# Mixture of experts on one Trainium2 core: token rows scattered to expert slots, results scattered back per tile

## The chip, the cores and the metric

The kernel runs on one core of one Trainium2 chip. The core has five engines that run their own instruction streams and meet at semaphores: TensorE (PE in the profile; PEld is its weight load), VectorE (DVE), ScalarE (ACT), GpSimd (POOL) and SyncE (SP), which here only starts DMA transfers. POOL starts DMAs too, the indirect ones: those whose rows in DRAM are picked by a list of indices. All transfers share 16 DMA engines. The metric is the device time of one execution in microseconds (us).

## The reference

The input is 2048 tokens of 128 values. Six blocks follow one another, each added to its input x:

```python
x = x + 0.5 * L0_ffn(layernorm(x))    # m1: 8 experts, 1 per token
x = x +       L0_attn(layernorm(x))   # a1: 8 heads of 32
x = x + 0.5 * L0_ffn(layernorm(x))    # m2
x = x + 0.5 * L1_ffn(layernorm(x))    # m3: 32 experts, 4 per token
x = x +       L1_attn(layernorm(x))   # a2: 16 heads of 8
x = x + 0.5 * L1_ffn(layernorm(x))    # m4
```

The change concerns the two `L1_ffn`, which compute for the rows `flat` of tokens:

```python
scores = softmax(flat @ router_w.T + router_bias)
topk_scores, topk_idx = top_k(scores, 4)
topk_scores = topk_scores / clip(topk_scores.sum(-1), 1e-12)
h = silu(flat @ gate_w[e].T) * (flat @ up_w[e].T)          # for each expert e
expert_out = h @ down_w[e].T
out = sum over the 4 chosen e of topk_score[e] * expert_out[e]
out = out + silu(flat @ sgate_w.T) * (flat @ sup_w.T) @ sdown_w.T
```

The last line is the shared feed-forward, which every token passes.

## The kernel before

The tokens lie in SBUF as 16 tiles of 128 (`x_sb`, and normed `xn`), and stages handle them as 4 chunks of 4 tiles. A stage is a block with one function per engine; at its end all engines meet, and the next block starts. In the profile a tile's name begins with its stage: `m4r` is the routing of m4, `m4d` its dispatch, `m4e` its experts, `m4g` the buffers of its gathers; `a2q` is the stage in which m3's results are added and the queries, keys and values of a2 are made, `a1s` and `a2s` are the attention scores, `fin` is the last stage.

A mixture m3 or m4 goes like this. 2048 tokens x 4 experts are 8192 rows, sorted by expert into slots. Each expert's slots are filled up to whole tiles of 128, which makes at most 96 tiles, handled as 24 groups of 4.

- Routing (`routing_phase`): a serial chain on VectorE from the logits to `place[p, k, t]`, the slot of choice k of token t*128+p, and `expert_row`, the expert of each tile. At its end `place` is split into lane and tile (lines 1237 to 1240). SP stores the normed rows to DRAM (`xn_dram`).
- Dispatch (`dispatch_phase`): the shared feed-forward, 16 steps of gate, up and down, and interleaved with it the `Inverse`: 16 steps in which VectorE makes one-hot matrices of lanes and tiles (lines 1333 and 1336) and TensorE multiplies them (line 1347), so that `token_at[lane, tile]` is the token of a slot. Only then (line 1341) POOL starts with the gathers (`Gathers.units`, line 1274), one indirect DMA of 128 rows per tile, from `xn_dram` into `x_places` in SBUF. 28 of 96 gathers are issued in this stage (`GROUPS_AHEAD = 7`).
- Experts (`swiglu_experts_phase`): POOL issues the other 68 gathers. SP copies a group of gathered tiles into a ring of 4 (`bring`, line 1285). TensorE transposes the four tiles, multiplies by gate and up, then by down; VectorE copies the four tiles' weights out of the resident table (line 1628) and makes the product of gate and up; ScalarE copies the transposed rows, makes the SiLU and copies the outputs to `y` (line 1603). SP stores `y` to `y_by_expert` in DRAM (line 1519), one store per group, from two buffers.
- Combine (`Combine`): in the next stage (`a2q` or `fin`) POOL gathers the rows of `y_by_expert` by `place`, 64 indirect DMAs into a ring of 16 (line 655), and VectorE adds each, times its routing weight, to `x_sb` (line 665). In `a2q`, `stream_phase` pipelines this by chunk with the norm, the projection and the rotation (lines 932 to 941); its rotation tables are loaded by SP at the start (line 959). In `fin` SP stores each chunk of `x_sb` to the output once it is added (line 1049).

The scores stage `a1s` runs 8 heads one after another. POOL there only fills constants and copies the values of a head, `copy_v` (line 354): for heads 0 and 1 at once, for head h + 2 when head h is done. TensorE waits for that copy at the start of a head's last product.

## Time and profile before

| | us |
|---|---|
| three runs, median (lowest to highest) | 2300.54 (2296.96 to 2300.95) |
| the profiled execution, time | 2301.09 |
| the profiled execution, span from first to last instruction | 2299.2 |
| busy in it: TensorE / VectorE / ScalarE / POOL | 1780.1 / 1447.6 / 1107.0 / 424.2 |
| m3, from its dispatch to the start of `a2q` | 969.4 to 1154.4 |
| `a2q` | 1154.4 to 1259.4 |
| m4: dispatch, then experts | 2028.6 to 2099.8, to 2213.4 |
| `fin` | 2213.4 to 2299.2 |

The times in the profile count from the first instruction. "Busy" counts instructions that do work; waits at semaphores are idle time, and the profile names what ended them. In rows of the timeline a name in brackets behind an instruction is that: the idle time before it and its releaser; "issue" is time in which the engine waited for nothing that the profile shows. PEclk is the granted clock of TensorE, as a share of full speed.

### The profile page before, as it was taken

The numbers are of one execution on the slowest core, as the hardware profiler recorded it, in microseconds if no ns is written. First come the engines' busy times: TensorE is split into PE (matmuls) and PEld (weight loads), VectorE is DVE, ScalarE is ACT, GpSimd is POOL, SyncE is SP. The second block draws the span as 40 slices with busy tenths as digits, with TensorE's granted clock in tenths as the row PEclk, the third lists the DMA queues.
The fourth block names the chain that finished last, engine by engine and source line by source line (L and its number), as shares of the span: only waits on it lengthen the run. The fifth ranks groups of instructions, "written<-read, shape, count | busy, mean of one in ns | idle before, by whom it ended". The sixth has DMA issues, their size and how long they took to land. (4 is left out here: it accounts for less than half of the span.)

```text
span 2299.2 us, 35505 instructions
## 1 busy us (share of the span) xinstructions
PE 1780.1 (77%) x10196; PEld 786.8 (34%) x10196; DVE 1447.6 (63%) x2554; ACT 1107.0 (48%) x2198; POOL 424.2 (18%) x488
## 2 busy tenths in 40 slices
PE   3977999999999587378613599999999998567730
PEld 3952222222222487248611022222222222335630
DVE  5446666666661444756345989999999994474422
ACT  1532355555566243114201078888888888412310
POOL 1231000000000022147464200000000000017736
PEclk9987799999999798598856599999999999788965
DMA  4123011100100111315632110110101010004642
GB/s 179 34 53 96 28 29 29 28 14 14 28 14 1 40 31 32 139 28 173 121 99 62 21 32 17 26 23 20 29 17 29 21 23 2 19 6 117 149 87 63
DMA packets 87563, 113.39 MB, mean 49 GB/s; under 512 B 16609, under 2 KB 67041, under 8 KB 86706
## 3 DMA queue, kind: packets, MB, share of 16 engines
q1 hardware_dynamic: 74674, 86.12, 12.7%
q0 software_dynamic: 12800, 26.24, 6.3%
q8 instruction: 37, 0.61, 0.1%
q14 instruction: 52, 0.43, 0.1%
HBM read 72.26 MB, written 27.46 MB: 43 GB/s over the span
## 5 line engine op out<-in xcount | busy, mean ns | idle before, releaser
L534 DVE TENSOR_REDUCE a2s_half_max<-a2s_ps_m 128x1 f32<-128x1024 f32 x512 | 597.0, 1218 | 33.5 <-PE a2s_ps_m L382 29.3
L504 ACT ACTIVATE a2s_probs<-a2s_ps_s 128x512 f32<-128x512 f32 x1024 | 534.7, 603 | 169.3 <-PE a2s_ps_s L406 168.3
L534 DVE TENSOR_REDUCE a1s_half_max<-a1s_ps_m 128x1 f32<-128x1024 f32 x256 | 311.5, 1224 | 166.1 <-PE a1s_ps_m L382 165.3
L504 ACT ACTIVATE a1s_probs<-a1s_ps_s 128x512 f32<-128x512 f32 x512 | 294.6, 597 | 249.3 <-PE a1s_ps_s L406 241.0
L406 PE MATMUL a2s_ps_s<-a2s_sq,a2s_sk 64*128 64x512 f16 x1024 | 298.3, 387 | 19.7 <-ACT a2s_probs L504 18.2
L419 PE MATMUL a1s_ps_o<-a1s_probs,a1s_vh 128*64 128x512 f32 x1024 | 277.8, 621 | 0.4 <-ACT a1s_o_sb L510 0.2
L419 PE MATMUL a2s_ps_o<-a2s_probs,a2s_vh 128*32 128x512 f32 x2048 | 274.6, 608 | 0.8 <-ACT a2s_probs L504 0.7
L382 PE MATMUL a2s_ps_m<-a2s_mk,a2s_mq 64*128 64x512 f16 x1024 | 211.7, 402 | 56.8 <-DVE a2s_half_max L534 34.9
L406 PE MATMUL a1s_ps_s<-a1s_sq,a1s_sk 98*128 98x512 f16 x512 | 192.3, 388 | 3.7 <-ACT a1s_probs L504 3.7
L406 PEld LDWEIGHTS a2s_ps_s<-a2s_sq,a2s_sk 64*128 64x128 f16 x1024 | 74.8, 93 | 321.5 <-ACT a2s_probs L504 291.1
L382 PE MATMUL a1s_ps_m<-a1s_mk,a1s_mq 96*128 96x512 f16 x512 | 170.4, 418 | 14.8 <-DMA a1s_mk<-parts_k 8.2
L406 PEld LDWEIGHTS a1s_ps_s<-a1s_sq,a1s_sk 98*128 98x128 f16 x512 | 46.5, 96 | 238.1 <-ACT a1s_probs L504 208.4
L354 POOL COPY a2s_vh<-a_v_all 128x128 f32 (+1 forms) x16 | 4.6, 292 | 610.2 <-PE a2s_ps_o L419 610.2
L382 PEld LDWEIGHTS a2s_ps_m<-a2s_mk,a2s_mq 64*128 64x128 f16 x1024 | 51.1, 95 | 161.1 <-DVE a2s_half_max L534 135.1
L1274 POOL DMA_INDIRECT m4g_x_places<-xn_rows,all_token_at x96 | 92.1, 959 | 65.3 <-DVE all_token_at L1341 32.6
L1274 POOL DMA_INDIRECT m3g_x_places<-xn_rows,all_token_at x96 | 92.0, 959 | 64.9 <-DVE all_token_at L1341 32.6
L419 PEld LDWEIGHTS a1s_ps_o<-a1s_probs,a1s_vh 128*64 128x64 f32 x1024 | 50.9, 135 | 107.8 <-issue 94.6
L354 POOL COPY a1s_vh<-a_v_all 128x512 f32 (+1 forms) x8 | 4.8, 611 | 438.6 <-PE a1s_ps_o L419 438.5
L382 PEld LDWEIGHTS a1s_ps_m<-a1s_mk,a1s_mq 96*128 96x128 f16 x512 | 48.3, 101 | 74.8 <-DVE a1s_half_max L534 39.3
L655 POOL DMA_INDIRECT a2q_got<-y_by_expert,all_place x64 | 61.4, 959 | 47.5 <-POOLq L54 28.3
L655 POOL DMA_INDIRECT fin_got<-y_by_expert,all_place x64 | 60.4, 944 | 46.8 <-PEq L1962 27.6
L419 PEld LDWEIGHTS a2s_ps_o<-a2s_probs,a2s_vh 128*32 128x32 f32 x2048 | 40.5, 108 | 69.1 <-issue 53.7
(488 smaller groups left out, 2285.1 us busy)
## 6 DMA issues: line engine op xcount, KB each, us to landing
all_experts<-in_L_experts SPq DMA_DIRECT2D x1, 6144.0 KB, 20.4
m3g_x_in<-m3g_x_places SPq DMA_DIRECT2D x24, 256.0 KB
y_by_expert<-m3e_y SPq DMA_DIRECT2D x24, 256.0 KB, 3.2
m4g_x_in<-m4g_x_places SPq DMA_DIRECT2D x24, 256.0 KB, 3.2
y_by_expert<-m4e_y SPq DMA_DIRECT2D x24, 256.0 KB
all_experts<-in_L_w SPq DMA_DIRECT2D x1, 4104.0 KB
xn_rows<-all_xn SPq DMA_DIRECT2D x4, 1024.0 KB, 5.1
a2s_mq<-parts_q SPq DMA_DIRECT2D x128, 32.0 KB
```

The lines of the kernel that those rows point to most:

```text
L354: pool.tensor_copy(vh[par][:, :, 0:HD], v_all[:, :, bass.ds(h * HD, HD)]).then_inc(v_in, 1)
L382: last = pe.matmul(ps_m[:, slot, b * BANK:(b + 1) * BANK], mq[of][rows, t * P:(t + 1) * P], mk[of][rows, col:col + BANK], start=True, stop ...
L406: pe.matmul(ps_s[:, q % SBANKS, :], sk[par][rows, kt * P:(kt + 1) * P], sq[par][rows, col:col + BANK], start=True, stop=True).then_inc(s_d ...
L419: last = pe.matmul(ps_o[g * W:(g + 1) * W, :], vh[par][:, kt, :], probs[:, (s * G + g) % SLOTS, :], start=(kt == 0), stop=(kt == NT - 1))
L504: act.activation(probs[:, q % SLOTS, :], ps_s[:, q % SBANKS, :], ACT.Exp, scale=scale).then_inc(exp_done, 1)
L534: dve.reduce_max(half_max[:, of, c // 2, c % 2:c % 2 + 1], ps_m[:, slot, :], AX.X).then_inc(m_used, 1)
L655: pool.indirect_dma_start(self.got[:, n % self.RING, :], None, self.y_dram, bass.IndirectOffsetOnAxis(ap=self.place[:, k, t:t + 1], axis=0))\
L1274: pool.indirect_dma_start(rows, None, self.xn_dram, bass.IndirectOffsetOnAxis(ap=self.token_at[:, t:t + 1], axis=0))\
```

## The change

In m3 and m4 alone (one expert per token in m1 and m2 keeps the old way):

- `rows[p, k, t, 0:130]` holds a token's normed row, and behind it its address `token * 4 + k` as an integer and its routing weight. Four copies on ScalarE, four iotas on POOL and the weight's multiplication write it in the routing stage. The split of `place` and the store of `xn` go.
- Dispatch: the inverse goes. POOL scatters the rows to their slots in DRAM (`x_by_slot`), 64 indirect DMAs of 128 rows of 520 bytes.
- Experts: SP loads each group with a plain DMA, into a ring of 8, once all scatters have landed. ScalarE scales each tile's output by the weight in its rows, 4 instructions instead of 1, into 4 buffers. POOL scatters each tile of outputs to `y_by_token` by the address in the rows: 96 indirect DMAs. The loop over groups is written out.
- The sum (`SumRows`): SP loads the four rows per token with 4 plain DMAs of 1 MB; VectorE adds them in three instructions per chunk.
- Slots that no token fills need an address too. During `a1s` POOL writes zero rows with addresses past the last token into all slots of both mixtures, 12 plain DMAs of 2048 rows. Each stands behind `copy_v(1, 1)` and ahead of `copy_v(2, 0)` in POOL's queue.

```diff
@@ scores_phase, POOL (a1s only)
             copy_v(0, 0)
             copy_v(1, 1)
+            if blanks:
+                pool.memset(blank[:, :, :], 0.0).then_inc(blank_set, 1)
+                pool.wait_ge(blank_set, 1)
+                pool.iota(blank[:, :, D:D + 1].bitcast(I32), pattern=[[P, BLANK], [0, 1]], base=N * L1_MOE.K,
+                          channel_multiplier=1).then_inc(blank_set, 1)
+                pool.wait_ge(blank_set, 2)
+                for x_slots in blanks:
+                    for part in x_slots.rearrange("(j i p) d -> j p i d", i=BLANK, p=P):
+                        pool.dma_start(part, blank[:, :, :]).then_inc(blanked, 16)
...
@@ class SumRows
+    def load(self, sp):
+        for c in range(NC4):
+            sp.dma_start(self.got[:, 4 * c:4 * c + 4, :, :].rearrange("p t k d -> p t (k d)"),
+                         self.y_tok[c * BANK * self.K:(c + 1) * BANK * self.K, :]
+                         .rearrange("(t p k) d -> p t (k d)", p=P, k=self.K)).then_inc(self.row_in[c], 16)
...
+        dve.tensor_tensor(self.pair[:, :, :, :], self.got[:, tiles, 0:2, :], self.got[:, tiles, 2:4, :], ALU.add)\
+           .then_inc(self.added, 1)
+        dve.wait_ge(self.added, 3 * c + 1)
+        dve.tensor_tensor(self.pair[:, :, 0, :], self.pair[:, :, 0, :], self.pair[:, :, 1, :], ALU.add)\
+           .then_inc(self.added, 1)
+        dve.wait_ge(self.added, 3 * c + 2)
+        dve.tensor_tensor(self.x_sb[:, tiles, :], self.x_sb[:, tiles, :], self.pair[:, :, 0, :], ALU.add)\
+           .then_inc(self.added, 1)
...
@@ routing_phase
+            if rows is not None:
+                for k in range(K):
+                    pool.iota(rows[:, k, :, D:D + 1].bitcast(I32), pattern=[[P * K, NT], [0, 1]], base=k,
+                              channel_multiplier=K)
...
                 act.activation(score[:, :, :], logits, ACT.Exp).then_inc(exp_done, 1)
+                for k in range(K):
+                    act.copy(rows[:, k, :, 0:D], xn[:, :, :])
...
@@ class Slots
+    RING = 8
...
+    def scatter(self, pool):
+        for k in range(self.ms.K):
+            for t in range(NT):
+                pool.indirect_dma_start(self.x_slots, bass.IndirectOffsetOnAxis(ap=self.place[:, k, t:t + 1], axis=0),
+                                        self.rows[:, k, t, :], None).then_inc(self.scattered, 16)
+
+    def bring(self, sp, g, stored):
+        if g == 0:
+            sp.wait_ge(self.scattered, 16 * NT * self.ms.K)
+        if g >= self.RING:
+            sp.wait_ge(stored[g % 4], (g - self.RING) // 4 * 64 + 64)
+        sp.dma_start(self.x_in[g % self.RING][:, :, :],
+                     self.x_slots[g * BANK:(g + 1) * BANK, :].rearrange("(i p) d -> p i d", p=P))\
+          .then_inc(self.brought[g % self.RING], 16)
...
@@ dispatch_phase
         def _(pool):
+            if slots:
+                slots.scatter(pool)
+                return
...
-                        inverse.pe(pe, 2 * (n - 1), 2 * n)
...
-                inverse.dve(dve, 2 * n, 2 * n + 2)
...
@@ swiglu_experts_phase, POOL and ScalarE
-            gathers.units(pool, first_units, ms.TILES // gathers.unit, t_done)
+            for g in range(GROUPS):
+                pool.wait_ge(y_copied, g + 3)
+                for i in range(4):
+                    pool.indirect_dma_start(y_tok, bass.IndirectOffsetOnAxis(
+                        ap=slots.x_in[g % slots.RING][:, i, D:D + 1].bitcast(U32), axis=0), y[g % 4][:, i, :], None)\
+                        .then_inc(stored[g % 4], 16)
+            for m in range(4):
+                pool.wait_ge(stored[m], 64 * (GROUPS // 4))
...
-                act.copy(y[par][:, :, :].rearrange("p i d -> p (i d)"), ps_y[:, par, :]).then_inc(y_copied, 1)
+                if g >= 4:
+                    act.wait_ge(stored[g % 4], 64 * (g // 4))
+                for i in range(4):
+                    last = act.activation(y[g % 4][:, i, :], ps_y[:, g % 2, i * P:(i + 1) * P], ACT.Identity,
+                                          scale=slots.x_in[g % slots.RING][:, i, D + 1:DX])
+                last.then_inc(y_copied, 1)
```

## Rows read from the trace of the kernel before

**Rows 1.** Busy us (count) per engine in three stages: dispatch, experts, last combine.

```profile
core 0: us, PE busy (x) PEld busy (x) DVE busy (x) ACT busy (x) POOL busy (x), PEclk, DMA share, GB/s
...
2028.60:2098.00 69.40, 49.58 (x256) 29.79 (x256) 37.23 (x101) 10.84 (x17) 26.97 (x31) 0.92 0.12 27
2102.00:2186.00 84.00, 66.35 (x538) 64.97 (x539) 45.40 (x107) 32.03 (x58) 63.88 (x67) 0.89 0.67 160
2213.00:2299.20 86.20, 0.00 (x0) 0.00 (x0) 22.50 (x64) 0.00 (x0) 60.40 (x64) 0.50 0.23 61
```

**Rows 2.** One line's instructions (L1274), the m4 gathers: durations, first and last start.

```profile
L1274 POOL DMA_INDIRECT m4g_x_places<-xn_rows,all_token_at x96: 938/944/1122, 2061.7 to 2185.6; - x96
```

**Rows 3.** Timeline, end of the m4 routing and start of its dispatch.

```profile
2027.23 0.20 DVE L1237 TENSOR_SCALAR m4r_split_i<-all_place 128x64 uint32<-128x64 uint32 x1
...
2027.67 0.19 DVE L1240 CAST all_tile<-m4r_split_i 128x64 f16<-128x64 uint32 x1
...
2028.64 0.24 POOL L1317 IOTA m4d_iota<- 128x128 f32 x1 [28.54 <-POOLq L1090]
```

**Rows 4.** Timeline, from the m4 dispatch into its experts' first output.

```profile
2095.48 0.94 POOL L1274 DMA_INDIRECT m4g_x_places<-xn_rows,all_token_at  x1 [0.30 <-issue]
2099.83 4.91 SPq L1285 DMA_DIRECT2D m4g_x_in<-m4g_x_places  x6
...
2102.22 1.97 PE L1545 MATMUL m4e_ps_t<-all_ident,m4g_x_in 128*128 128x128 f32 x8 [14.87 <-DMA m4g_x_in<-m4g_x_places]
...
2111.77 0.58 ACT L1603 COPY m4e_y<-m4e_ps_y 128x512 f32<-128x512 f32 x1 [0.30 <-PE m4e_ps_y L1565]
```

**Rows 5.** Timeline, the last output copy of the m4 experts and the first last-combine gather.

```profile
2208.69 0.59 ACT L1603 COPY m4e_y<-m4e_ps_y 128x512 f32<-128x512 f32 x1 [1.09 <-PE m4e_ps_y L1565]
2214.07 0.94 POOL L655 DMA_INDIRECT fin_got<-y_by_expert,all_place  x1 [27.57 <-PEq L1962]
```

**Rows 6.** Timeline, the end of the program.

```profile
2292.73 0.94 POOL L655 DMA_INDIRECT fin_got<-y_by_expert,all_place  x1 [0.30 <-issue]
...
2295.27 0.35 DVE L665 SCALAR_TENSOR_TENSOR all_x<-fin_got,all_weight,all_x 128x128 f32<-128x128 f32 x1 [0.89 <-DMA fin_got<-y_by_expert,all_place]
```

**Rows 7.** DMA issues: destination and source, KB each, median us to landing.

```profile
all_experts<-in_L_experts SPq DMA_DIRECT2D x1, 6144.0 KB, 20.4
...
xn_rows<-all_xn SPq DMA_DIRECT2D x4, 1024.0 KB, 5.1
...
all_x<-in_x SPq DMA_DIRECT2D x4, 256.0 KB, 3.8
```

**Rows 8.** Timeline, start of the stage after the first mixture (a2q).

```profile
1154.43 0.35 SPq L959 DMA_DIRECT2D a2q_table<-in_cos  x1
```

**Rows 9.** Timeline, the last chunk of a2q and the next stage's start.

```profile
1237.63 0.87 DVE L752 BATCH_NORM_STATS2 a2q_stats<-all_x 128x6 f32<-128x128 f32 x4
...
1244.08 1.12 DVE L769 TENSOR_SCALAR all_xn<-all_x,a2q_meanvar,a2q_rstd 128x128 f32<-128x128 f32 x4
...
1250.22 0.69 DVE L932 TENSOR_TENSOR a2q_product<-a2q_ps,a2q_table 128x512 f32<-128x512 f32 x1 [5.02 <-PE a2q_ps L915]
...
1255.37 1.42 DVE L941 SCALAR_TENSOR_TENSOR a2q_part<-a2q_rotated,all_score_scale,a2q_part 128x512 f16<-128x512 f32 x2 [0.19 <-ACT a2q_part L951]
...
1259.35 0.32 SPq L293 DMA_DIRECT2D a2s_mq<-parts_q  x1
```

**Rows 10.** Timeline of POOL alone in the first attention (a1s).

```profile
201.75 1.16 POOL L354 COPY a1s_vh<-a_v_all 128x512 f32<-128x512 f32 x2
316.54 0.61 POOL L354 COPY a1s_vh<-a_v_all 128x512 f32 x1 [113.63 <-PE a1s_ps_o L419]
...
381.01 0.61 POOL L354 COPY a1s_vh<-a_v_all 128x512 f32 x1 [63.85 <-PE a1s_ps_o L419]
```

**Rows 11.** Lines of code in the m4 experts (2102 to 2186 us), gathers and weight copies.

```profile
L1274 POOL DMA_INDIRECT m4g_x_places<-xn_rows,all_token_at x67 | 64.7, 965 | 20.4 <-issue 20.4
L1628 DVE COPY m4e_wt<-all_experts 128x384 f32 x88 | 33.5, 394 | 18.1 <-issue 15.5
```

More of the change, by code:

```diff
@@ L27 @@
 NC4 = N // BANK
+DX = D + 2
+BLANK = 16
 EPS = 1e-5
@@ L669, in wait_x, with __init__, load, dve @@
         eng.wait_ge(self.added, 4 * (c + 1) * self.K)
+class SumRows(Step):
+    def __init__(self, sc, ms, y_tok, x_sb):
+        self.K, self.y_tok, self.x_sb = ms.K, y_tok, x_sb
+        self.got = sc.sb("got", [P, NT, ms.K, D])
+        self.pair = sc.sb("pair", [P, 4, 2, D])
+        self.row_in = [sc.sem(f"row_in{c}") for c in range(NC4)]
+        self.added = sc.sem("added")
+    def load(self, sp):
+        for c in range(NC4):
+            sp.dma_start(self.got[:, 4 * c:4 * c + 4, :, :].rearrange("p t k d -> p t (k d)"),
+                         self.y_tok[c * BANK * self.K:(c + 1) * BANK * self.K, :]
+                         .rearrange("(t p k) d -> p t (k d)", p=P, k=self.K)).then_inc(self.row_in[c], 16)
+    def dve(self, dve, c):
+        tiles = slice(4 * c, 4 * c + 4)
+        dve.wait_ge(self.row_in[c], 16)
+        if c:
+            dve.wait_ge(self.added, 3 * c)
+        dve.tensor_tensor(self.pair[:, :, :, :], self.got[:, tiles, 0:2, :], self.got[:, tiles, 2:4, :], ALU.add)\
[6 more added lines that the diff above has]
+           .then_inc(self.added, 1)
+    def wait_x(self, eng, c):
+        eng.wait_ge(self.added, 3 * (c + 1))
 class AttnOut(Step):
@@ L986, in _ @@
     def _(sp):
+        source.load(sp)
         if sync_start:
@@ L1046, in _ @@
     def _(sp):
+        source.load(sp)
         for c in range(NC4):
@@ L1293, in wait, with __init__ @@
             eng.wait_ge(self.gathered[slot], uses * (16 * self.unit) + 16 * self.unit)
+class Slots:
+    RING = 8
+    def __init__(self, sc, ms, rows, place, x_slots):
+        self.ms, self.rows, self.place, self.x_slots = ms, rows, place, x_slots
+        self.x_in = [sc.sb(f"x_in{i}", [P, 4, DX]) for i in range(self.RING)]
+        self.scattered = sc.sem("scattered")
+        self.brought = [sc.sem(f"brought{i}") for i in range(self.RING)]
+    def scatter(self, pool):
[11 more added lines that the diff above has]
+          .then_inc(self.brought[g % self.RING], 16)
+    def wait(self, eng, g):
+        eng.wait_ge(self.brought[g % self.RING], 16 * (g // self.RING + 1))
 class Inverse:
@@ L1349, in pe, with dispatch_phase @@
             mm.then_inc(self.hot_used, 1)
-def dispatch_phase(nc, prefix, ms, xnT, lane, tile, token_at, gathers, first_units, shared, x_sb, arrivals, score_scales):
+def dispatch_phase(nc, prefix, ms, xnT, lane, tile, token_at, gathers, first_units, shared, x_sb, arrivals, score_scales,
+                   slots=None):
     with ExitStack() as ctx:
         sc = Scope(nc, ctx, prefix)
-        inverse = Inverse(sc, ms, lane, tile, token_at)
+        inverse = None if slots else Inverse(sc, ms, lane, tile, token_at)
         if shared:
@@ L1480, in swiglu_experts_phase @@
         hidden = [sc.sb(f"hidden{i}", [P, BANK]) for i in range(2)]
-        y = [sc.sb(f"y{i}", [P, 4, D]) for i in range(2)]
+        y = [sc.sb(f"y{i}", [P, 4, D]) for i in range(4)]
         ps_t = sc.ps("ps_t", [P, 2, BANK])
@@ L1485, in swiglu_experts_phase @@
         ps_y = sc.ps("ps_y", [P, 2, BANK])
-        stored = [sc.sem(f"stored{i}") for i in range(2)]
+        stored = [sc.sem(f"stored{i}") for i in range(4)]
         t_done = sc.sem("t_done")
@@ L1495, in swiglu_experts_phase @@
         block = ctx.enter_context(nc.Block())
-        y_g = y_dram.rearrange("(g i p) d -> g p i d", i=4, p=P)
         def run_bodies(eng, one, after=0):
-            for g in range(4):
-                one(g, g, g // 2, g // 4)
-            with eng.Fori(1, GROUPS // 4 - 1) as i:
-                for m in range(4):
-                    one(i * 4 + m, m, i * 2 + m // 2, i)
-            for g in range(GROUPS - 4, GROUPS + after):
-                one(g, g % 4, g // 2, g // 4)
+            for g in range(GROUPS + after):
+                one(g, g % 4)
         def there(g, ahead):
@@ L1569, in _, with one @@
             pe.sem_inc(y_done, 2)
-            transposes(0, 0, 0)
-            transposes(1, 1, 0)
+            transposes(0, 0)
+            transposes(1, 1)
             gate_up(0, 0)
-            def one(g, m, half, turn):
+            def one(g, m):
                 if there(g, 2):
-                    transposes(g + 2, (m + 2) % 4, turn + (m + 2) // 4)
+                    transposes(g + 2, (m + 2) % 4)
                 if there(g, 1):
@@ L1607, in _, with one @@
             silu(0, 0)
-            def one(g, m, half, turn):
+            def one(g, m):
                 if there(g, -1):
-                    copy_y(g - 1, (m + 1) % 2, half - (m + 1) % 2)
+                    copy_y(g - 1)
                 if there(g, 2):
```

88 lines of the change are left out of this document (50 added, 38 removed).

## The prediction

> **What bounds the kernel now.** I read the stage table first, because a share over the whole program hides the stages that the change touches. In the second mixture TensorE works 49.6 of 69.4 us in the dispatch and 66.4 of 84 us in the experts; in the last combine it does nothing and POOL is busy 60.4 of 86.2 us with 64 instructions [rows 1]. Next comes the pace of those POOL instructions, the indirect row gathers. Each keeps POOL for 0.94 us, and with the 0.30 us before the next it is a beat of 1.25 us for 128 rows [rows 2, 4, 6]. The reader should see that nearly everything from the routing to the next stage is counted in such beats: 28 gathers in the dispatch, 68 in the experts, 64 in the combine. 160 beats are 200 us of the 270.6 us between the start of the m4 dispatch (2028.64) and the end of the span at 2299.2 [rows 3]. The chain of waits that ended last shows only the last combine, and runs gather after gather.
>
> What isn't covered by beats is what can be won. In m4 the first gather starts at 2061.7, 33 us into the dispatch, since the inverse (which token sits in which slot) is needed for it [rows 2, 3]. After the last one, at 2185.6, POOL waits until 2214.07 [rows 2, 5]. The number of indirect transfers of a mixture stays 160 in the new kernel (64 scatters of token rows, 96 scatters of results), so this change wins by the gaps that it closes, and loses by those that it opens.
>
> **The change, part by part (m4 and the end).** Times count from the dispatch's start, 2028.64 [rows 3].
>
> Routing: four small VectorE operations go, from 2027.23 to 2027.86, 0.6 us at the end of a serial chain [rows 3]. The new copies of the token rows on ScalarE and the new iotas on POOL lie beside that chain, on engines that wait for it (POOL's 28.5 us of idle time in the row of 2028.64); I cost them at nothing, and if that cover were gone they'd be about 9 us, four copies of 2048 columns at some 0.6 us per 512 [rows 4]. The store of the normed rows goes from SP's queue; nobody waited for it.
>
> Dispatch: 64 scatters start at once, instead of 28 gathers after 33 us. 63 x 1.25 + 0.94 = 79.6 us. The shared feed-forward lies beside them: TensorE's 49.6 us of the stage, less the matmuls of the inverse, fit under it [rows 1]. Before, the last gather of the stage ended at 2096.42 (67.8 us) [rows 4], so this part costs 11.8 us. No trace here shows a scatter; the nearest rows are the gathers, the same instruction with the index on the other side, with rows of 512 instead of 520 bytes. I take their 1.25 us. It is bounded from both sides: by 0.94 us, the busy time with no gap behind it, and by the dearest m4 gather of 1.12 us [rows 2], with the gap 1.42 us. I stay at 1.25, since both stages of gathers have it; 0.1 us on a scatter moves the whole by 32 us, 320 of them.
>
> First group: SP issued 3.4 us after the last gather of the dispatch (2096.42 to 2099.83) [rows 4]. The last scatter has landed by then: the last gather's row was added 2.54 us after its issue [rows 6]. The first group is then loaded from DRAM, which now lies on the path: 256 KB took 3.8 us to land, where the first SBUF copy was there after 2.4 us [rows 4, 7]. So the first transposes start at 79.6 + 3.4 + 3.8 = 86.8 us; before it was 73.6. From there to the first finished output is 10.1 us (2102.22 to 2112.35) [rows 4], plus 0.6 us for four scaled copies in place of one: 97.5.
>
> Experts: 96 result scatters on POOL, 95 x 1.25 + 0.94 = 119.7 us, which end at 217.2. Nothing else is as slow: a group of four tiles has 5.0 us, and in the old experts, which ran at the same beat of four gathers per group, TensorE had work for 79% of the time and ScalarE for 38% [rows 1]. The four scaled copies add about 0.6 us per group to ScalarE. The loads are eight groups deep and the outputs four, so a wait for a store is one for a scatter that POOL has issued long ago. The store queue on SP is gone. After the last scatter come 1.6 us to landing (2.54 less 0.94) and 1.0 us to the next stage: 219.8. Before it was 185 (SP free for the last stage just ahead of POOL's 2214.07) [rows 5]. Dispatch and experts together lose 35 us.
>
> Last combine: 64 gathers go, and four plain loads of 1 MB come, issued together. 6 MB took 20.4 us [rows 7]; with 2 us of it taken as fixed (256 KB took 3.8, so it is no more than that), 4 MB are 2 + 4/6 x 18.4 = 14.3 us. VectorE's adds for a chunk are one of 1024 columns and two of 512; at 0.69 us per 512 [rows 9] 2.8 us, and only the last chunk's aren't covered. From the last add's end (2295.62) to the end of the span are 3.6 us [rows 6]. 219.8 + 14.3 + 2.8 + 3.6 = 240.5, against 270.6. With the routing m4 and the end win 30.7 us. The gain of the combine alone is 65 us; more than half of it is given back by the two stages ahead.
>
> **The same for m3 and the stage behind it.** The 35 us of loss are the same: the first mixture had the same 185 us from its dispatch to the next stage. The stage behind it does more than add: norm, projection and rotation per chunk. It took 104.9 us (1154.43 to 1259.35) [rows 8, 9]. What is late once the rows are there is its own chain: the last chunk, with no gather to wait for, ran from its scaling at 1244.08 to 1256.79, 12.7 us, with 5.0 us in which VectorE waited for TensorE [rows 9]. The new adds (2.8 us) and the next chunk's statistics (0.9 us and a little more) fit into these 5 us. So: first load 5.1 us [rows 7], adds 2.8, statistics and deviation 1.5, 9.4 us; four chunks of 12.7; 2.6 us to the next stage (1256.79 to 1259.35). The two rotation tables of 1 MB now queue behind the 4 MB of rows on SP; by 20.4 us for 6 MB [rows 7] they are there some 4.7 us after the first rotation could start (9.4 + 1.3 + 5.0). 9.4 + 50.8 + 2.6 + 4.7 = 67.5 us, a gain of 37.4. With 0.6 of routing, m3 wins 3.0 us in all.
>
> **The blanks.** In the first attention POOL gets, after its first two copies, a fill of 2080 columns, an iota and 12 plain stores of 2048 rows of 520 bytes each, and behind them in its queue stands the copy that it made at 316.54 [rows 10]. That copy is needed when head 1 ends, at 381.01 [rows 10]. POOL is free at about 206, so the stores have (381.0 - 206 - 0.6)/12 = 14.5 us each. No plain POOL store is in the trace. The one end is the indirect's 0.94 us whatever the number of rows: 15 us in all. The other is the full beat of 1.25 us per 128 rows: 20 us each, 240 us, and the copy 65 us late, with TensorE in order behind it. By the 0.94 us alone per 128 rows a store is 15.1 us, 7 us late. A price per row as high as an indirect's, each with an index of its own, seems the far end; I take a store at some 5 us, hidden, and 2 us for transfers that share the 16 DMA engines with the first heads' loads.
>
> The Trainium skill (DMA: Bandwidth & Descriptors, section Anatomy of one DMA) calls descriptor generation on this path small, with many descriptors before their cost shows, and fits 2.0 us plus bytes/436 GB/s. By an estimate from that page a store of 1.06 MB would take 4.4 us, all twelve 53 us, and the sum would stay as it is; no run here shows it yet.
>
> **The sum.** 2301.1 us of the profiled execution - 30.7 - 3.0 + 2.0 = 2269.4; that execution is 0.5 us above the median of 2300.5, so 2269.
>
> **Rivals.**
> Dear blanks. The point is 14.5 us per store; from 17.1 us on (31.7 us late) the gain is gone, and at 20 us the time is 2269 - 2 + 65 = 2332, slower. The 7.4 ns per row of a gather speak for it, that a gather reads an index for each row speaks against. 13%.
> Dear scatters. All 320 stand on the path; each 0.1 us more costs 32 us: 2301, no change, at 1.35 us; 2323 at the 1.42 us above. For it speaks that no scatter is in the trace, and that results go to DRAM; against it that a gather varies by 0.02 us between stages, and that 8 rows per DMA engine in 1.25 us leave much room. 13%.
> POOL held by VectorE. The expert stage copies weights, four per group of 0.39 us, beside POOL's transfers. If each copy held POOL for its whole length, a group would take 1.6 us more, 24 x 1.6 x 2 = 76 us, 2345. The gathers beside the same copies took 965 ns on average against 944 alone [rows 2, 11], so the held time is 0.02 us each. 2%. The Trainium skill (SBUF — State Buffer, section SBUF: two separate sides) states such a lock: an fp32 copy from SBUF to SBUF on VectorE can lock GpSimd out of writing descriptors. The trace doesn't agree for these copies.
> Cheaper than thought: scatters at 1.15 us, or a2q without the table wait and with shorter chunks. 2235 to 2250. 9%.
> The gaps don't close as written (the 4 MB loads slow, because each row of four is 2 KB; a stage boundary that waits for the DMA queue): this stays within 15 us and belongs to the forecast.
>
> **How the numbers follow.** Forecast 2269 with 63%, its own range 2250 to 2290. The range of 2238 to 2316 leaves out the worst of the blanks and of the scatters, the lock, and a part of the cheaper case, about 2 in 10. A measurement here can tell 0.2%, 4.6 us, from no change. Faster: 63% + 9% + 3% of the dear scatters + 2% of the blanks = 77%. Same: 5%, from both. Slower: 18%: 7% scatters, 9% blanks, 2% the lock.
>
> **What would show it.** POOL's line of the scatters: count 64 and 96 per mixture, mean near 944 ns, gap 0.30. The m4 dispatch must be some 80 us long with TensorE idle at its end; the experts some 135 us with POOL busy without a hole after the first output; the last stage some 21 us; a2q some 67 us, with a DMA of the tables as the releaser of the first rotation. POOL's first copy behind the blanks must start at or ahead of 381 us of the old clock, and TensorE must not wait for it. The prediction is wrong if a scatter costs more than a gather by 0.1 us, if TensorE waits for POOL in a1s, or if another engine than POOL sets the groups' 5.0 us.

## The result and the profile after

The changed kernel takes 2288.92 us (median of 10 runs, 2286.9 to 2293.72); before it takes 2300.07 us (10 runs). The ratio is 0.9958, 95% interval 0.9949 to 0.9966: 0.4% faster. 31 us were forecast and 11 measured; 2289 us still lies just inside the forecast's own range of 2250 to 2290. The profiled execution took 2286.9 us, at the fast end of its runs, with a span of 2285.2 us, 14.0 us below that of before. The accounts below are of these two executions.

Two lines of the page after the change:

```profile
span 2285.2 us, 34830 instructions
...
PE 1758.6 (77%) x10068; PEld 770.3 (34%) x10068; DVE 1372.9 (60%) x2280; ACT 1145.7 (50%) x2350; POOL 446.9 (20%) x504
```

The stages of m4 in the new kernel, busy us and count of each engine. The windows are cut at POOL's instructions: the 64 scatters of token rows, the 96 scatters of results, what lies between the last of them and the next stage, and the last stage.

```profile
core 0: us, PE busy (x) PEld busy (x) DVE busy (x) ACT busy (x) POOL busy (x), PEclk, DMA share, GB/s
2033.00:2114.10 81.10, 43.79 (x192) 26.41 (x190) 13.55 (x20) 10.17 (x17) 61.89 (x64) 0.77 0.16 52
2131.40:2254.80 123.40, 73.52 (x607) 70.37 (x606) 43.14 (x100) 47.69 (x135) 94.38 (x96) 0.88 0.29 86
2254.80:2265.80 11.00, 0.00 (x0) 0.00 (x0) 0.00 (x0) 0.00 (x0) 0.00 (x0) 0.50 0.02 6
2265.80:2285.20 19.40, 0.00 (x0) 0.00 (x0) 10.44 (x12) 0.00 (x0) 0.00 (x0) 0.50 0.76 270
```

[rows 1] is what answers to it. POOL now goes from its first scatter to its last in both stages with no hole but the 0.30 us between two of them, TensorE works 43.8 us of the 81.1, and the last stage has shrunk from 86 us to 19.4, with the 16 DMA engines 76% busy. The third window has no counterpart: 11.0 us in which no engine is busy and almost no transfer runs.

The scatters on the page (busy, mean ns | idle before, releaser), where [rows 2] had the gathers:

```profile
L1615 POOL DMA_INDIRECT y_by_token<-m4e_y,m4g_x_in x96 | 94.4, 983 | 46.3 <-issue 28.4
L1615 POOL DMA_INDIRECT y_by_token<-m3e_y,m3g_x_in x96 | 93.8, 977 | 46.4 <-issue 28.3
...
L1376 POOL DMA_INDIRECT x_by_slot_m<-m4g_rows,all_place x64 | 61.9, 967 | 47.2 <-SPq L1453 28.0
```

The timeline at the end of the m4 dispatch, which answers to [rows 4]:

```profile
2113.14 0.96 POOL L1376 DMA_INDIRECT x_by_slot_m<-m4g_rows,all_place  x1 [0.30 <-issue]
2119.63 3.98 SPq L1384 DMA_DIRECT2D m4g_x_in<-x_by_slot_m  x7
...
2122.33 0.90 PE L1629 MATMUL m4e_ps_t<-all_ident,m4g_x_in 128*128 128x128 f32 x3 [44.12 <-DMA m4g_x_in<-x_by_slot_m]
```

5.5 us pass from the end of the last scatter (2114.10) to SP's first load. Before, it was 3.4 us. At the end of the m4 experts, as in [rows 5]:

```profile
2253.78 0.97 POOL L1615 DMA_INDIRECT y_by_token<-m4e_y,m4g_x_in  x1 [0.30 <-issue]
2265.77 0.36 SPq L704 DMA_DIRECT2D fin_got<-y_by_token  x1
```

From 2254.75, the last scatter's end, to 2265.77 are 11.0 us. I had counted 2.6. The last stage itself, the first and the last chunk of VectorE's sums, as in [rows 6]:

```profile
2271.48 1.23 DVE L713 TENSOR_TENSOR fin_pair<-fin_got 128x1024 f32<-128x1024 f32 x1 [43.53 <-DMA fin_got<-y_by_token]
...
2279.83 1.22 DVE L713 TENSOR_TENSOR fin_pair<-fin_got 128x1024 f32<-128x1024 f32 x1
...
2281.82 0.69 DVE L719 TENSOR_TENSOR all_x<-all_x,fin_pair 128x512 f32<-128x512 f32 x1
```

The stage behind m3 begins and ends here, as in [rows 8, 9]; first its beginning, then the next stage's first instruction:

```profile
1188.29 0.95 POOL L1615 DMA_INDIRECT y_by_token<-m3e_y,m3g_x_in  x1 [0.30 <-issue]
1200.34 0.92 SPq L704 DMA_DIRECT2D a2q_got<-y_by_token  x2
```

```profile
1263.95 0.33 SPq L299 DMA_DIRECT2D a2s_mq<-parts_q  x1
```

Step by step, in us of the m4 half, from POOL's first scatter at 2033.01:

| step | predicted | measured | off |
|---|---|---|---|
| 64 scatters | 79.6 | 81.1 | +1.5 |
| to SP's first load | 3.4 | 5.5 | +2.1 |
| load to the first transposes | 3.8 | 2.7 | -1.1 |
| to the first output | 10.7 | 9.1 | -1.6 |
| 96 scatters | 119.7 | 123.4 | +3.7 |
| to the last stage | 2.6 | 11.0 | +8.4 |
| last stage | 20.7 | 19.4 | -1.3 |
| sum | 240.5 | 252.2 | +11.7 |

The m3 half has the same steps off by the same amounts (+0.9, +2.1, -1.0, -1.6, +3.0, +8.5), and a2q takes 63.6 us where 67.5 were forecast: 8 us in all. Together the halves miss by 20 us, and the two rows with the ends of the scatter stages miss by 21 us, taken in both mixtures; the other rows nearly cancel. The profiled execution misses its forecast (2269.4) by 17.5 us. The difference is nearly all made of the 0.65 us from each dispatch's start to its first scatter, which the table leaves out, and of the stages ahead of m3, which came out 2.9 us better than forecast: the blanks' transfers were counted with 2 us, and no cost shows.

The blanks did no harm. All 12 stores were issued between 205.3 and 250 us; the first attention's last products, the second of these fences, ran from 252.6 to 754.4 us. The copy that was feared for, the third, starts at 316.61, where it started at 316.54 before (duration min/median/max in ns, then first and last start; the third is of the timeline):

```profile
L372 POOL DMA_DIRECT2D x_by_slot_m<-a1s_blank x12: 1152/1160/1232, 205.3 to 248.8; - x12
...
DMA to landing us min/median/max: 8.6/19.3/31.5
```

```profile
L436 PE MATMUL a1s_ps_o<-a1s_probs,a1s_vh x1024: 592/628/1116, 252.6 to 754.4; 128*64 128x512 f32 x171
```

```profile
316.61 0.61 POOL L360 COPY a1s_vh<-a_v_all 128x512 f32 x1 [66.65 <-PE a1s_ps_o L436]
```

### The profile page after: what moved, and what is told of

Same layout as the page of the kernel before. It is cut to its first block and busy times, and to the rows that moved or that the text cites. A ratio compares the mean times of both kernels' runs of the same rounds, so it can differ in the third digit from the quotient of the medians.

```text
span 2285.2 us, 34830 instructions
## 1 busy us (share of the span) xinstructions
PE 1758.6 (77%) x10068; PEld 770.3 (34%) x10068; DVE 1372.9 (60%) x2280; ACT 1145.7 (50%) x2350; POOL 446.9 (20%) x504
## 5 line engine op out<-in xcount | busy, mean ns | idle before, releaser
L1615 POOL DMA_INDIRECT y_by_token<-m4e_y,m4g_x_in x96 | 94.4, 983 | 46.3 <-issue 28.4
L1615 POOL DMA_INDIRECT y_by_token<-m3e_y,m3g_x_in x96 | 93.8, 977 | 46.4 <-issue 28.3
L436 PEld LDWEIGHTS a1s_ps_o<-a1s_probs,a1s_vh 128*64 128x64 f32 x1024 | 50.8, 135 | 107.4 <-issue 95.1
L1376 POOL DMA_INDIRECT x_by_slot_m<-m4g_rows,all_place x64 | 61.9, 967 | 47.2 <-SPq L1453 28.0
L1376 POOL DMA_INDIRECT x_by_slot_m<-m3g_rows,all_place x64 | 61.3, 959 | 47.3 <-SPq L1453 28.1
L1629 PE MATMUL m4e_ps_t<-all_ident,m4g_x_in 128*128 128x128 f32 x96 | 16.2, 294 | 66.2 <-DMA m4g_x_in<-x_by_slot_m 66.2
```

The costliest lines, as they stand in the source:

```text
L436: last = pe.matmul(ps_o[g * W:(g + 1) * W, :], vh[par][:, kt, :], probs[:, (s * G + g) % SLOTS, :], start=(kt == 0), stop=(kt == NT - 1))
L1376: pool.indirect_dma_start(self.x_slots, bass.IndirectOffsetOnAxis(ap=self.place[:, k, t:t + 1], axis=0), self.rows[:, k, t, :], None).then ...
L1615: pool.indirect_dma_start(y_tok, bass.IndirectOffsetOnAxis(ap=slots.x_in[g % slots.RING][:, i, D:D + 1].bitcast(U32), axis=0), y[g % 4][:, ...
L1629: last = pe.transpose(ps_t[:, par, i * P:(i + 1) * P], slots.x_in[g % slots.RING][:, i, 0:D], ident[:, :])
```

## The experiments

**What fills the 11 us.** The trace has a record that the tables of busy time leave out: a DRAIN instruction of POOL, the one with which it ends a stage. Its recorded start can lie ahead of the last transfer's issue; so what counts is the time from the later of its start and the end of the last indirect transfer's issue to its end. Here it is in both kernels and three of the runs, for stages of the two mixtures in which the last rows had moved within 1.3 us of the last issue (the stages for which that does not hold stand further down):

```
kernel, stage                       transfers   start of DRAIN   last issue ends   DRAIN ends   us
before, a2q (64 gathers)               64          1220.30          1235.66         1240.94    5.28
before, last stage (64 gathers)        64          2278.71          2293.68         2298.96    5.29
after, m4 dispatch                     64          2098.88          2114.10         2119.39    5.29
after, m4 experts (waits on POOL)      96          2256.30          2254.75         2264.20    7.90
waits on SP, m4 experts                96          2241.85          2257.12         2265.03    7.91
drain in the middle, first, m3         48          1112.72          1128.03         1132.02    3.99
drain in the middle, last, m3          48          1194.75          1193.20         1198.71    3.97
fewer scatters, m3 experts             48          1136.48          1134.93         1140.46    3.98
fewer scatters, m4 experts              4          2100.27          2098.44         2100.65    0.38
```

In the new kernel's m4 the 11.0 us are 1.55 from the last scatter to the start of DRAIN, 7.90 of DRAIN and 1.57 to SP's load. Theory 1: POOL clears up behind each indirect transfer of a stage, and the stage can't end before. Theory 2: the time belongs to the rows themselves, on their way to DRAM. Three runs tell them apart; a fourth looks at the scatter's own price.

**e1_wait_on_sp**: the new kernel, with the waits for the last scatters on SP.

```diff
@@ swiglu_experts_phase
         def _(sp):
             for g in range(GROUPS):
                 slots.bring(sp, g, stored)
+            for m in range(4):
+                sp.wait_ge(stored[m], 64 * (GROUPS // 4))
...
-            for m in range(4):
-                pool.wait_ge(stored[m], 64 * (GROUPS // 4))
```

> The waits for the last result scatters stand on SP's queue instead of POOL's, so POOL can start to clear up behind its indirect transfers (the DRAIN record, 7.9 us in both expert stages) at once after the last issue, and not 1.5 us later. Theory 1, the 11.0 us from the last scatter's end to the next stage are POOL's own clearing, a piece of work for 96 transfers that starts when POOL gets to it: the gap falls by at least the 1.5 us, and by 5.7 if it becomes the 5.3 us that are seen after the dispatch's 64 scatters: 3 to 11 us off the whole, 2278 to 2286. Theory 2, the gap is the transfers' own (rows on their way to DRAM): it stays 11.0 us and the time stays 2289.

Measured: 2287.58 us (ratio to before 0.9937, 0.9912 to 0.9961). The results' scatters and the loads behind them (first and last start at the end of each line):

```profile
L1617 POOL DMA_INDIRECT y_by_token<-m3e_y,m3g_x_in x96: 954/962/1133, 1069.0 to 1191.2; - x96
L1617 POOL DMA_INDIRECT y_by_token<-m4e_y,m4g_x_in x96: 964/971/1122, 2133.9 to 2256.2; - x96
L704 SPq DMA_DIRECT2D a2q_got<-y_by_token x4: 359/500/1405, 1201.8 to 1203.3; - x4
L704 SPq DMA_DIRECT2D fin_got<-y_by_token x4: 360/500/1297, 2266.6 to 2268.1; - x4
```

The last m4 scatter ends at 2257.12, the loads start at 2266.6: 9.5 us in place of 11.0, and 9.6 in m3. The clearing starts as soon as POOL is free and still takes 7.91 us, where the last row had moved 0.9 us after the last issue. So it is POOL's own work and not a wait for landings. The gap fell by the 1.5 us that theory 1 gave as the least; the 5.7 us that I held possible was wrong: 5.3 us was the price of 64 transfers, not a price after the issue. The time did not follow: 2278 to 2286 was expected, and 2287.58 is 1.3 us below the new kernel, with intervals of the two ratios that overlap (the new kernel's is 0.9949 to 0.9966). What shows the cause is the gap in the trace, not the total.

**e2_mid_drain**: one more drain of POOL, after 48 of the 96 scatters.

```diff
@@ swiglu_experts_phase, POOL
             for g in range(GROUPS):
+                if g == GROUPS // 2:
+                    pool.drain()
                 pool.wait_ge(y_copied, g + 3)
```

> A drain of POOL is added after 48 of the 96 result scatters of each mixture. Theory 1a, the clearing costs by the number of transfers since the last one: the last DRAIN falls from 7.9 to about 4 us, the added one takes about 4 us plus the 2 us of landing, and the whole grows by 4 to 6 us (two mixtures, about 2 to 3 each). Theory 1b, it costs 7.9 us each time whatever the number: the last DRAIN stays 7.9 and the whole grows by some 18 us. Theory 2, only the landings count: the added one costs 2 us, and the last gap stays 11.0.

Measured: one run, 2287.58 us, a span of 2285.9 us against 2285.2. The added DRAIN took 3.99 us, and the last one fell from 7.90 to 3.97. The last scatters and the loads behind them (first and last start at the end of each line):

```profile
L1617 POOL DMA_INDIRECT y_by_token<-m4e_y,m4g_x_in x96: 963/967/1120, 2131.7 to 2258.4; - x96
L704 SPq DMA_DIRECT2D a2q_got<-y_by_token x4: 360/500/1385, 1200.4 to 1201.9; - x4
L704 SPq DMA_DIRECT2D fin_got<-y_by_token x4: 359/501/892, 2266.4 to 2267.9; - x4
```

The last scatter ends at 2259.35, so the gap to the next stage is 7.1 us instead of 11.0: it shrinks by what DRAIN shrinks. Theory 1a, the price goes by number, holds; the 4 to 6 us more that it was to cost did not come: it moves the work, and it adds none that this one run could show.

**e3_fewer_scatters**: the kernel leaves out 48 of m3's 96 result scatters and 92 of m4's. Its other edits, not shown, fill `y_by_token` with five plain stores of SP in m3's routing and fit the waits, those of SP's loads too, to what is still sent.

```diff
@@ swiglu_experts_phase
...
+    SENT = 12 if prefix == "m3e" else 1
...
-            for g in range(GROUPS):
+            for g in range(SENT):
                 pool.wait_ge(y_copied, g + 3)
...
-                if g >= 4:
+                if 4 <= g < SENT + 4:
                     act.wait_ge(stored[g % 4], 64 * (g // 4))
...
```

> Leaves out result scatters: m3 sends only the first 48 tiles, m4 only the first 4 (the sums then hold other rows, that were filled in ahead). The experts are then bound by TensorE, so the time itself falls by some 60 us in m4; it is not the question. The question is POOL's DRAIN at the end of the experts: theory 1a, by number, 4.0 us for 48 and 0.3 us for 4; theory 1b, a fixed price, 7.9 us both times; theory 2 (transfers on their way) nothing beyond some tenths, since all have landed long before.

Measured: DRAIN took 3.98 us for 48 and 0.38 us for 4. With 7.90 for 96 the three lie on a line: 0.05 us and 0.082 us per indirect transfer, and the 5.3 us for 64 lie on it too. The time was 2185.74 us (one run), 103 below the new kernel; without the scatters m4's experts went from the first output to the next stage in 71 us (2093.4 to 2164.6) in place of 134, since TensorE then sets the pace.

**e4_no_weight_copies**: from the fifth group on VectorE copies one column in place of four experts' weights.

```diff
@@ swiglu_experts_phase, stage()
-                for i, e in enumerate(experts):
-                    last = dve.tensor_copy(wt[m][:, i, :], w["experts"][:, bass.ds(e * SIZE, SIZE)])
+                cols = SIZE if type(g) is int and g < 4 else 1
+                for i, e in enumerate(experts if cols > 1 else experts[:1]):
+                    last = dve.tensor_copy(wt[m][:, i, 0:cols], w["experts"][:, bass.ds(e * SIZE, cols)])
```

> Leaves out VectorE's copies of the experts' weights from group 4 on (one column is copied instead of 4 x 384), so the results use wrong weights. If VectorE's copies are what lengthens POOL's scatters in the expert stage (mean 977 and 983 ns where the median is 958 and 967), the means fall to the medians and the 96 scatters take 1.8 us less per mixture; a rest of 0.96 us in place of a gather's 0.944 is then the scatter's own. If the copies don't matter the mean stays at 977 to 983. In both cases the whole changes by less than 5 us; more would mean that the copies hold POOL as a whole.

Measured: one run, 2286.65 us, within 5 us of the new kernel as expected. The scatters without the copies beside them (min/median/max in ns):

```profile
L1615 POOL DMA_INDIRECT y_by_token<-m3e_y,m3g_x_in x96: 955/962/971, 1066.7 to 1186.8; - x96
L1615 POOL DMA_INDIRECT y_by_token<-m4e_y,m4g_x_in x96: 964/971/985, 2132.7 to 2253.8; - x96
```

The longest fell from 1142 and 1119 ns to 971 and 985, the means from 977 and 983 to 960 and 970. The copies lengthened a scatter by 13 to 17 ns on average; from the first scatter to the last were 1.7 us less in m3 and 1.3 us less in m4. What is left, 960 to 970 ns against a gather's 944, is the scatter's own. The Trainium skill (SBUF — State Buffer, section SBUF: two separate sides) has VectorE's fp32 copies lock GpSimd out of writing descriptors for the copy's length. The trace does not agree for these copies. Held 1.6 us in each group, as I priced it, the 96 scatters would have been some 32 us shorter here, for the 20 groups whose copies went; they were at most 1.7.

**Where the gain comes from.** The next two runs take one part of the change, and mend the end of the stage.

**e5_gathered_sum**: token rows scattered, results stored plainly by SP and gathered in the next stage. POOL does nothing in the experts; the gathered rows already hold their weight, so the combine adds them times 1.0 (these edits are not shown).

```diff
@@ swiglu_experts_phase, SP
+            for g in range(slots.RING):
+                slots.bring(sp, g, None)
             for g in range(GROUPS):
-                slots.bring(sp, g, stored)
+                sp.wait_ge(y_copied, g + 3)
+                sp.dma_start(y_tok[g * BANK:(g + 1) * BANK, :].rearrange("(i p) d -> p i d", p=P), y[g % 4][:, :, :])\
+                  .then_inc(stored[g % 4], 16)
+                if g + slots.RING < GROUPS:
+                    slots.bring(sp, g + slots.RING, None)
...
@@ combine
-                return SumRows(s, ms, y_tok, x_sb)
+                return Combine(s, ms, place, weight, y_tok, x_sb)
```

> One part of the change alone: token rows are scattered to slots as in the new kernel (80 us of POOL in the dispatch), but the outputs, scaled by their weight, are stored by plain DMAs and gathered again by slot in the next stage, as before. Theory 1 (each indirect transfer costs POOL 1.25 to 1.28 us and 0.082 us more at the end of its stage, and POOL is the bound wherever it has work): the experts need 71 us from their first output to the next stage, as with the scatters left out, instead of 134, and the combines 85.8 and 104.9 us again instead of 19.4 and 63.7. m4 with the end 5 us longer than the new kernel, m3 with a2q some 19 us shorter: 2274. Theory 2, the combine by plain loads is where all of the gain comes from: the time goes back to that of before or above, 2300 or more.

Measured: 2277.6 us (ratio 0.9905, 0.9888 to 0.9921), 11 us faster than the whole change and 4 us above what was expected. The gathers of the two combines and SP's stores:

```profile
L675 POOL DMA_INDIRECT a2q_got<-y_by_token,all_place x64: 940/944/1299, 1141.4 to 1221.8; - x64
L675 POOL DMA_INDIRECT fin_got<-y_by_token,all_place x64: 947/952/1061, 2189.0 to 2268.3; - x64
L1611 SPq DMA_DIRECT2D y_by_token<-m3e_y x24: 359/360/360, 1066.1 to 1135.9; - x24
L1611 SPq DMA_DIRECT2D y_by_token<-m4e_y x24: 359/360/360, 2114.5 to 2184.3; - x24
```

With SP storing, a group of the experts takes 3.0 us (2114.5 to 2184.3 for 24), and in that stretch TensorE is busy nearly all the time, at full clock:

```profile
2114.00:2184.00 70.00, 68.58 (x614) 68.19 (x612) 43.00 (x102) 49.53 (x137) 0.00 (x0) 1.00 0.54 147
```

m3 with a2q takes 278.9 us from the first scatter, 16.5 less than in the new kernel (19 forecast), m4 with the end 258.9, 6.7 more (5 forecast). The experts took 74.5 us from the first store to the next stage, 3.5 more than expected in each mixture. From the dispatch's start to the next stage a mixture takes 174 us here, where it was 185, and the two combines take what they took before (105.8 and 85.7 us): that is the gain of the scattered token rows alone. Theory 1 holds, theory 2 falls: the plain loads of the sum are not worth what the 96 result scatters cost, where the next stage has work to hide gathers behind.

**e6_early_sum_loads**: the waits stand on SP as in e1, and behind them SP issues the sum's loads, still in the expert stage. The definition of `load_sum` and the passing of its buffers are not shown.

```diff
@@ swiglu_experts_phase
             for g in range(GROUPS):
                 slots.bring(sp, g, stored)
+            for m in range(4):
+                sp.wait_ge(stored[m], 64 * (GROUPS // 4))
+            load_sum(sp, y_tok, got, sum_in)
...
-            for m in range(4):
-                pool.wait_ge(stored[m], 64 * (GROUPS // 4))
...
@@ build
+        flat = sc.sb("rows", [P, L1_MOE.K * NT * DX])
+        rows = flat[:, :].rearrange("p (k t d) -> p k t d", k=L1_MOE.K, t=NT)
+        got = flat[:, 0:NT * L1_MOE.K * D].rearrange("p (t k d) -> p t k d", t=NT, k=L1_MOE.K)
```

> The new kernel with the waits for the last scatters on SP, and the four loads of the sum issued by SP still in the expert stage, into the buffer of the token rows (free by then), so that they run beside POOL's clearing. The clearing stays (7.9 us, stage change 9.6 us after the last scatter), but the first chunk is then in SBUF when the next stage starts. Theory 1: the first add starts 9.7 us after the last scatter's end instead of 16.9 us; 7 us less in each of the two stages, 2274 to 2276 in all. Theory 2, transfers that run beside the clearing slow it or wait for it: 2287 as without the early loads.

Measured: 2275.72 us (ratio 0.9894, 0.9878 to 0.9911). The last result scatter of m4, and the first addition:

```profile
L1618 POOL DMA_INDIRECT y_by_token<-m4e_y,m4g_x_in x96: 963/967/1118, 2127.4 to 2249.9; - x96
```

```profile
2260.40 1.22 DVE L706 TENSOR_TENSOR fin_pair<-all_rows 128x1024 f32<-128x1024 f32 x1 [36.35 <-PEq L56]
```

The scatter that started at 2249.9 ended at 2250.87, and 9.5 us later VectorE added, with the rows already there; in the new kernel 16.7 us lay between (2254.75 to 2271.48). DRAIN took 7.90 us again (7.91 in m3), beside 4 MB of transfers, so they neither slow it nor wait for it.

**e7_blanks_four_times**: the blanks' cover, tried by four times the work.

```diff
@@ build
+    spare = [nc.dram_tensor(f"spare{i}", [L1_MOE.TILES * P, DX], F32, kind="Internal").ap() for i in range(6)]
...
-                             score_scale[n][:, 2:3], (x_slots["m3"], x_slots["m4"]) if n == 0 else ())
+                             score_scale[n][:, 2:3], (x_slots["m3"], x_slots["m4"], *spare) if n == 0 else ())
```

> The blank rows are written four times over (36 more plain POOL stores, into spare tensors). In the new kernel 12 of them took POOL 43.5 us between first and last issue, 3.95 us each, all hidden in a1s. At that pace 48 are done at 205 + 190 = 395 us; POOL's next copy is needed at 380, so the whole grows by some 15 us, and by 2.9 us at most for clearing up 36 more transfers at the end of a1s if that isn't hidden: 2300 to 2306. If the stores cost TensorE nothing even then (the copy is not what it waits for), 2289. If a1s has hidden costs of the blanks already, they show as more than 18 us here.

Measured: one run, 2392.36 us, 103 above the new kernel: a miss. The spare stores, three stretches of a1s, and the waits of TensorE (us in total, times, longest):

```profile
L372 POOL DMA_DIRECT2D spare<-a1s_blank x36: 1152/1152/1161, 255.1 to 483.2; - x36
```

```profile
205.00:300.00 95.00, 86.46 (x268) 17.56 (x267) 71.28 (x66) 29.04 (x51) 18.66 (x17) 0.74 0.92 184
300.00:400.00 100.00, 82.01 (x326) 21.39 (x322) 50.69 (x52) 46.65 (x81) 20.14 (x18) 0.91 0.97 183
400.00:500.00 100.00, 20.52 (x65) 5.50 (x65) 9.32 (x10) 9.18 (x16) 16.05 (x15) 0.55 0.93 174
```

```profile
PE a1s_ps_o L436 <- POOL a1s_vh L360: 74.0, 1, 74.0
PE a1s_ps_s L423 <- DMA a1s_sq<-max_rows: 23.4, 2, 12.7
```

The stores go out in bursts of 7, some 1.15 us apart, and then POOL sits still for some 38 us; from burst to burst are 44 to 47 us, 6.5 us per store, with the DMA engines 92 to 97% busy. The 3.95 us that I had read from 12 stores was the pace of their issue, with a queue that was still filling up: the seventh landed only 31.5 us after its issue. With 6.5 us per store the copies for heads 2 and 3 came at 484.3 us, and TensorE stood 74.0 us for the first, once. Another 23.4 us it stood in two waits for the loads of a head (`a1s_sq`), which share the full DMA engines; in the new kernel it has no such wait in this stretch. That is 97 of the 105.5 us by which the spans differ. In the rest the clock has a part (granted 0.91 from 300 to 400 us, where the new kernel has 1.00), not taken apart. None of it is a hidden cost of the new kernel, as the expectation would have had it: its a1s, up to the last product, ends 1.8 us earlier than before (754.4 against 756.2). In the new kernel's profiled execution the last of the 12 stores has landed at 274.4 us, 5.8 us per store from the first issue on. By an estimate from e7's 6.5 us a1s has room for twice as many stores, and DMA engines, not POOL, are what they use up. I had taken 5 us in the prediction; it stayed hidden. At the end of a1s DRAIN took 0.9 us with 48 stores, 0.8 with 12 and 0.6 in the kernel before with none: no 0.082 us for each plain store shows there, and the 2.9 us allowed for them did not come.

**e8_gathered_then_early**: m3 as in e5, m4 as in e6 (the cut in the first branch is e5's loop).

```diff
@@ swiglu_experts_phase, SP
+            if got is None:
+                ...
+                return
             for g in range(GROUPS):
                 slots.bring(sp, g, stored)
+            for m in range(4):
+                sp.wait_ge(stored[m], 64 * (GROUPS // 4))
+            load_sum(sp, y_tok, got, sum_in)
@@ combine
+            if got:
+                return SumRows(s, ms, got[0], sum_in, x_sb)
+            return Combine(s, ms, place, weight, y_slots if ms.K > 1 else y_dram, x_sb)
```

> A combination: m3 with the gathered sum (its next stage has work to hide a part of the gathers), m4 with scattered results and the early loads of the sum. Theory 1 adds the two gains: 2289 - 19 for m3 - 7 for m4 = 2263. If the gain of m3 is less than 19 us, e5 shows the same shortfall.

Measured: 2263.09 us (2260.7 to 2266.11; ratio to before 0.9839, 0.9822 to 0.9855), as forecast. It is the fastest of all kernels here, 26 us below the change as made.

## Why the prediction missed

The direction, the bound and the balance were right: POOL's beat of indirect transfers sets both stages, the combine's gain is given back in part by the stages ahead, and no other engine sets a group's pace. The size was wrong by 20 of 31 us, and it would have been wrong by more without some luck: the terms that were priced too high (the first loads and the path to the first output, a2q, the last stage, the blanks) took back 13 us.

- The step that failed is the end of a stage: "After the last scatter come 1.6 us to landing (2.54 less 0.94) and 1.0 us to the next stage", and "SP issued 3.4 us after the last gather" of the dispatch, taken over from before. Both are too small, by 8.4 and 2.1 us in each mixture, 21 us together. The 1.6 us to landing came (1.55); POOL's DRAIN behind them, 7.9 us, had no term at all; and the 1.0 us, for which the prediction names no row, measured 1.6. I took these numbers from places where they meant something else: 3.4 us was what passes behind 28 gathers (DRAIN ends 3.2 us after the last of them), and at the end of the old experts POOL had long been done (its last gather at 2185.6, DRAIN at 2199.99, the next stage at 2214.07), so its clearing was covered by other work. The change moved POOL to the end of the stage. e1, e2 and e3 show the price, 0.082 us per indirect transfer since the last DRAIN: 64 cost 5.3 us and 96 cost 7.9 us. I had asked what is late next, and had not asked what POOL itself still does.
- The scatter's price: the term "I take their 1.25 us" was small by 1 to 3%. It rests in part on a reading that was off, "since both stages of gathers have it": the old dispatch's gathers kept 1.25 us, but the 68 of the old experts, beside the weight copies, kept 1.27 (965 ns and the gap [rows 11]). Measured are 1.264 us (m3) and 1.27 us (m4) in the dispatch, 1.282 and 1.288 us beside VectorE's copies. Over the 320 scatters that is 9 us. e4 splits it: 14 to 26 ns are the scatter's own, 13 to 17 ns the copies'.
- The way to the first output: "plus 0.6 us for four scaled copies in place of one" was right. The four took 1.14 us and the one 0.58:

```profile
2130.00 1.14 ACT L1687 ACTIVATE m4e_y<-m4e_ps_y,m4g_x_in 128x128 f32<-128x128 f32 x4 [0.30 <-PE m4e_ps_y L1649]
```

  What was too long is the part ahead of them, 7.7 us from the first transpose where 9.6 had been read from before. TensorE came to the higher of its two clocks 3.2 us after its first transpose (two matmuls of a tile in 0.39 us instead of 0.64), in the kernel before only after 6.2 us; ahead of that transpose it had stood idle for 44 us here and for 15 before; the granted clock was 0.75 from the first load to the first scatter (2119.6 to 2131.4) and 0.66 in the same part before. That is 1.1 of the 1.9 us, since the first eight pairs took 2.3 us in place of 3.4; the rest is open. The first loads from DRAM took 2.7 us in place of 3.8. Both misses lie on the safe side.
- The last stage: 20.7 against 19.4 us. The first load was there after 5.7 us and the last after 13.7, against 14.3; they landed 2.7 us apart, and VectorE's adds, 2.8 us a chunk as priced, were just slower, so the last chunk's began 0.3 us after its landing. What followed the last add took 2.7 us in place of 3.6.
- a2q: 67.5 against 63.6. The wait for the rotation tables came, but took 2.2 us or so in place of 4.7:

```profile
1218.90 0.69 DVE L986 TENSOR_TENSOR a2q_product<-a2q_ps,a2q_table 128x512 f32<-128x512 f32 x1 [3.43 <-PE a2q_ps L969]
```

  The profile names TensorE, but VectorE waits here for both tables as well, and the second of them landed at 1218.88. The rotation starts 6.0 us after the chunk's projection does; in the next chunk it is 3.8 us. The four chunks without this wait took 48.6 us in place of 50.8, and the way to the first scaling 10.2 in place of 9.4.
- Rivals: the dear blanks did not come, and their point lies elsewhere than I put it: in e7 POOL issues a store in 1.15 us and then sits still behind every seventh, and the DMA engines, 92 to 97% busy, set 6.5 us. Dear scatters came in small, 0.014 to 0.038 us each in place of 0.1. The lock of POOL by VectorE is 0.015 us a scatter. The Trainium skill (DMA: Bandwidth & Descriptors, Anatomy of one DMA) calls the making of descriptors a small cost, and the trace agrees, with 1.15 us for a store of 2048 rows; the 4.4 us per store that I estimated from its fit were low against 5.8 in the new kernel and 6.5 in e7.

Not all stages lie on the line. In the kernel before DRAIN ended 13.8 and 13.5 us after the issue of the last of the 68 gathers of the old experts, where the line gives 5.6. Most of that is a wait for the rows: by the trace's DMA records the last of them moved 10.7 and 10.3 us after the last issue, beside SP's copies and stores (DMA share 0.67 [rows 1]), and DRAIN ended 3.2 us later. For 16, 24 and 28 gathers, with the last row 1.3 to 2.5 us after the issue, it was 2.3 to 3.8 us, where the line gives 1.4 to 2.3; it ended 1.0 to 1.5 us after the last row. So DRAIN ends neither before POOL has cleared up nor before the last rows have moved and a little more; how the two add up no run took apart. The old experts' clearing was not on the path, that of the 28 in the dispatch was. Why scatters in m4 take 9 ns more than in m3 is open too.

## What to carry to other kernels

Count indirect transfers by their whole price: the beat on the issuing engine, and what that engine must clear up before its stage may end (here 1.25 to 1.29 us and 0.082 us). The second part is free as long as the engine is done early, and appears in full, with no busy engine to show it, when a change makes it the last one; put loads of the next stage beside it. And before 96 scatters replace 64 gathers for the sake of plain loads, look at what the next stage can hide: behind m3 the gathers were the better choice, behind m4 the scatters.

## What I had not expected of the hardware

POOL needs 0.082 us per indirect transfer at the end of a stage, on a line through 4, 48, 64 and 96 transfers, also when all their rows have long landed, and whether it is done at once or in two parts. Where rows are late it waits for them on top: 68 gathers took 13.5 us. A plain POOL store of 2048 rows of 520 bytes is issued in 1.15 us, seven in a row, but the 16 DMA engines take 5.8 us for it in the new kernel and 6.5 in e7, at 92 to 97% load with the loads of the heads beside it.
